# A decoder layer on one core: earlier expert weight pieces, last batch summed sooner, shares moved behind the token rows, a shorter start

**Profiler page.** One profiled execution on the slowest core, in us unless ns is written; L12 is line 12 of the kernel. 1 busy time (PEld: TensorE's weight loads), 2 busy tenths in 40 slices (PEclk: granted clock), 3 DMA queues, 4 the chain that ended last, 5 costly groups with the idle time before them and its releaser, 6 DMA issues. The chain is left out here.

```text
span 544.8 us, 11903 instructions
## 1 busy us (share of the span) xinstructions
PE 497.5 (91%) x4215; PEld 420.9 (77%) x4216; DVE 341.3 (63%) x743; ACT 321.8 (59%) x762; POOL 145.9 (27%) x145
## 2 busy tenths in 40 slices
PE   8989999999999999999999899998847999999970
PEld 4778888888898888888779777776735888888860
DVE  6166667666654666666558377776764666766654
ACT  4377777778625777777673178988214544455330
POOL 5610000003100000000000119999311555555530
PEclk9999999999999999999999899999759999999995
DMA  8512111111010112110000023444054545554427
GB/s 269 167 58 61 58 57 40 57 59 59 19 40 4 59 58 58 58 58 20 0 1 2 0 79 117 129 144 147 11 173 136 163 140 161 173 168 143 150 77 231
DMA packets 25043, 49.10 MB, mean 90 GB/s; under 512 B 2977, under 2 KB 12210, under 8 KB 25010
## 3 DMA queue, kind: packets, MB, share of 16 engines
q1 hardware_dynamic: 20434, 40.65, 23.7%
q0 software_dynamic: 2240, 6.04, 3.3%
q10 hardware_dynamic: 2336, 1.97, 1.2%
HBM read 42.48 MB, written 6.16 MB: 89 GB/s over the span
## 5 line engine op out<-in xcount | busy, mean ns | idle before, releaser
L715 PE MATMUL psum<-a_xt_hi,a_qk_hi 128*128 128x512 f32 x128 | 54.0, 422 | 0.0
L1446 POOL DMA_INDIRECT picks_dram<-x_wout,e_pick_row x23 | 38.7, 1684 | 53.1 <-DVE x_wout L1600 53.1
L627 DVE COPY a_weights_t<-psum 64x256 f32<-64x256 f32 x32 | 13.7, 427 | 60.6 <-PE psum L832 60.6
L715 PE MATMUL psum<-a_xt_hi,a_qk_lo 128*128 128x512 f32 x128 | 50.2, 392 | 0.0
L715 PE MATMUL psum<-a_xt_lo,a_qk_hi 128*128 128x512 f32 x128 | 50.0, 391 | 0.0
L1017 ACT ACTIVATE x_probs<-psum,x_neg_max 128x128 f32<-128x128 f32 x128 | 45.8, 406 | 6.3 <-DVE x_neg_max L1074 6.3
L1487 ACT ACTIVATE e_inner_hi<-psum 128x512 fp32r<-128x512 f32 x23 | 13.7, 597 | 57.9 <-PE psum L1662 57.9
L965 POOL MEMSET x_v_pad<- 128x1024 f32 x1 | 1.0, 952 | 167.5 <-POOLq L261 167.5
L1653 PE MATMUL psum<-expert_w_hi,e_x_hi 128*128 x92 | 38.3, 417 | 2.2 <-DVE e_x_lo L1578 2.2
L846 PE MATMUL psum<-a_weights_t,a_v 64*128 64x64 f32 x256 | 35.0, 276 | 3.4 <-issue 2.6
L986 POOL TENSOR_TENSOR expert_w_lo<-x_xn_t,expert_w_hi 128x1024 fp32r<-128x1024 f32 x16 | 37.7, 2358 | 1.3
(11 more groups left out here) (234 smaller groups left out, 1482.2 us busy)
## 6 DMA issues: line engine op xcount, KB each, us to landing
x_k_t<-in_expert_wo SPq DMA_DIRECT2D x23, 512.0 KB, 3.5
a_qk_raw<-in_wqk SPq DMA_DIRECT2D x32, 256.0 KB, 2.7
x_xn_t<-in_expert_w SPq DMA_DIRECT2D x16, 512.0 KB, 3.8
a_wv_raw<-in_wv SPq DMA_DIRECT2D x17, 256.0 KB, 2.8
xn_dram<-xn SPq DMA_DIRECT2D x2, 1024.0 KB
x_sb<-in_x SPq DMA_DIRECT2D x2, 512.0 KB, 4.8
x_k_t<-in_wo SPq DMA_DIRECT2D x1, 1024.0 KB, 10.1
x_v<-in_wo SPq DMA_DIRECT2D x1, 1024.0 KB, 12.6
```

The source lines that it names most:

```text
L627: dve.tensor_copy(weights_t[SEG:P, :, 0:2, :], t_ps[SEG:P, :, 0:2, :]).then_inc(wt_ready, 1)
L715: last = pe.matmul(out, pick_l(left[a], k), pick_r(right[b], k), start=start and n == 0, stop=n == 3 * KD - 1, skip_group_check=not start)
L1446: pool.indirect_dma_start(out=picks_dram, out_offset=bass.IndirectOffsetOnAxis(ap=pick_row[:, tile:tile + 1], axis=0), in_=y_rows[:, slot, ...
```

**Starting point.**

- runs: 544.30, 551.51, 555.57 us, median 551.51
- profiled execution: 546.6 us, span 544.8 us, mean granted clock 0.97
- busy: TensorE 497.5 us (91%), VectorE 341.3 (63%), ScalarE 321.8 (59%), GpSimd 145.9 (27%)
- one load of an expert weight piece (512 KB), from issue to landing: 3.8 us
- one subtraction that makes the low part of a piece (GpSimd, line 986): 2358 ns, 16 times

**Reference program.**

```python
x = x + delta_memory_attention(layernorm(x))        # 16 heads of 128, segments of 64, batches of 8
x = x + cross_attention(layernorm(x), ctx)          # 16 heads of 16, causal, over 128 context rows
x = x + experts(layernorm(x))

def experts(x):                                     # 8 experts, 256 -> 512 -> 256
    top_w, top_i = top_k(x @ gate, 2)
    share = softmax(top_w)
    return sum(share[k] * ((silu(x @ w0[top_i[k]]) * (x @ w1[top_i[k]])) @ wo[top_i[k]]) for k in range(2))
```

**Change tried.** At the start, ScalarE makes the high part of the first transposed block ahead of the first weight split and of the second block behind it, and TensorE runs 2 fillers instead of 8 before the first projection. In the second phase the first three expert weight pieces are loaded into `probs_t`, the buffer of the transposed weights, without waiting for the query projections; the first copies into `probs_t` wait until those pieces are split. Two norms instead of four run ahead of the last batch's sum, and the order around it shifts; fillers stand between the transposes of the router. In the third phase the shares of the two picks are worked out behind the token rows, one product moves from VectorE to GpSimd, and the first matmuls of a tile wait for the high part of the columns alone.

```diff
@@ attention_phase, ScalarE
+            transposed_x(0, [0])
             split_qk(0, 0, 0)
+            transposed_x(0, [1])
             split_wv(0, 0)
-            transposed_x(0)
             std_of(1)
@@ attention_phase, TensorE
             transpose_x(0)
-            keep_busy(8)
+            keep_busy(2)
             pe.wait_ge(xt_lo_ready, KD)
             project(0, 0, 0, False)
@@ cross_phase (EARLY = 3)
+    def raw_piece(n):
+        if n < EARLY:
+            return probs_t[:, n % 2, :, :].rearrange("p h t -> p (h t)")
+        return xn_t[:, n % 2, :]
+    def piece_loaded(n):
+        return w_loaded[n % 2 + (0 if n < EARLY else 2)]
@@ cross_phase, SyncE
-            sp.wait_ge(q_done, B // 2)
             for n in range(PIECES):
-                if n >= 2:
+                if n == EARLY:
+                    sp.wait_ge(q_done, B // 2)
+                if 2 <= n < EARLY or n >= EARLY + 2:
                     sp.wait_ge(w_split, n - 1)
-                sp.dma_start(xn_t[:, n % 2, :], c.expert_w[n // 2][:, ...]).then_inc(w_loaded[n % 2], 16)
+                sp.dma_start(raw_piece(n), c.expert_w[n // 2][:, ...]).then_inc(piece_loaded(n), 16)
@@ cross_phase, GpSimd
-                if n >= 2 and n % 2 == 0 and n // 2 + 1 < B:
-                    pad_values(n // 2 + 1)
+                if n >= EARLY + 1 and n % 2 == 0 and n // 2 < B:
+                    pad_values(n // 2)
@@ cross_phase, copy_weights of ScalarE and of VectorE
-                if u >= 2:
+                if u < 2:
+                    act.wait_ge(w_split, EARLY)
+                else:
                     act.wait_ge(pv_done, u // 2)
@@ cross_phase, VectorE
-            for b in range(HB):
+            for b in range(2):
                 layernorm(b)
             add_output(B - 1)
             dve.wait_ge(stats_made, B)
             dve.bn_aggr(c.meanvar[:, B - 1, :], c.stats[:, B - 1, :]).then_inc(var3_ready, 1)
-            for b in range(HB, B - 1):
+            for b in range(2, 6):
                 layernorm(b)
             dve.wait_ge(std3_ready, 2)
             dve.reciprocal(c.rstd[:, B - 1:B], c.std[:, B - 1:B]).then_inc(ln3_chain, 1)
+            layernorm(6)
             dve.wait_ge(ln3_chain, 2)
             layernorm(B - 1)
@@ cross_phase, ScalarE: std_of the last batch
-                if i == 1:
+                if i == 0:
@@ cross_phase, TensorE
                 transpose_xn(i)
                 if i > 0:
                     choose(i - 1)
+                if i in (1, 2):
+                    keep_busy(2, 3)
@@ expert_phase, GpSimd
+            pool.wait_ge(reached_ready, 1)
+            pool.tensor_tensor(in_tile[:, :, :], reached[:, :, :], pick_no[...], ALU.mult).then_inc(in_tile_ready, 1)
@@ expert_phase, VectorE
-            dve.wait_ge(ratio_ready, 1)
-            chained(dve.tensor_scalar(share[:, 1, :], ratio[:, :], 1.0, None, ALU.add))
-            chained(dve.reciprocal(share[:, 0, :], share[:, 1, :]))
-            chained(dve.tensor_tensor(share[:, 1, :], share[:, 0, :], ratio[:, :], ALU.mult))
             dve.wait_ge(counts_done, 1)
...
-            dve.tensor_tensor(in_tile[:, :, :], reached[:, :, :], pick_no[...], ALU.mult)
...
             dve.tensor_copy(owner[:, 0, :], owner_f[:, :]).then_inc(owner_known, 1)
+            dve.wait_ge(ratio_ready, 1)
+            chained(dve.tensor_scalar(share[:, 1, :], ratio[:, :], 1.0, None, ALU.add))
+            chained(dve.reciprocal(share[:, 0, :], share[:, 1, :]))
+            chained(dve.tensor_tensor(share[:, 1, :], share[:, 0, :], ratio[:, :], ALU.mult))
             chained(dve.tensor_copy(pick[:, :], invert_ps))
@@ expert_phase, TensorE
+            pe.wait_ge(in_tile_ready, 1)
             for n in range(PICKS):
...
                 if i == 0:
-                    pe.wait_ge(x_lo_ready, tile + 1)
+                    pe.wait_ge(x_ready, tile + 1)
                 for k in range(KD):
                     pe.matmul(h_ps[slot][i], x_hi[:, slot, k, :], c.expert_w_hi[:, cols], start=k == 0, stop=False)
                     pe.matmul(h_ps[slot][i], x_hi[:, slot, k, :], c.expert_w_lo[:, cols], start=False, stop=False)
+                    if i == 0 and k == 0:
+                        pe.wait_ge(x_lo_ready, tile + 1)
                     last = pe.matmul(h_ps[slot][i], x_lo[:, slot, k, :], c.expert_w_hi[:, cols], start=False, stop=k == KD - 1)
```

More of the change, by code:

```diff
@@ L444, in evacuate_values, with transposed_x @@
                 act.activation(v_sb[:, slot, 2 * part:2 * part + 2, :], v_ps, ACT.Copy).then_inc(v_ready, 1)
-            def transposed_x(half):
-                for k in range(KD):
+            def transposed_x(half, blocks=range(KD)):
+                for k in blocks:
                     act.wait_ge(xt_done, half * KD + k + 1)
@@ L871 @@
 PIECES = 2 * NE
+EARLY = 3
 CROSS_SCALE = 1.0 / float(HD) ** 0.5
@@ L925, in cross_phase @@
     xt3_done, xt3_ready, logits_done = sem("e_xt_done"), sem("e_xt_ready"), sem("e_logits_done")
-    w_loaded = [sem(f"e_w_loaded{i}") for i in range(2)]
+    w_loaded = [sem(f"e_w_loaded{i}") for i in range(4)]
     w_hi_ready, w_split = sem("e_w_hi_ready"), sem("e_w_split")
@@ L955, in _ @@
         def _(sp):
-            sp.wait_ge(q_done, B // 2)
             for n in range(PIECES):
-                if n >= 2:
+                if n == EARLY:
+                    sp.wait_ge(q_done, B // 2)
+                if 2 <= n < EARLY or n >= EARLY + 2:
                     sp.wait_ge(w_split, n - 1)
-                sp.dma_start(xn_t[:, n % 2, :], c.expert_w[n // 2][:, (n % 2) * PIECE:(n % 2 + 1) * PIECE]).then_inc(w_loaded[n % 2], 16)
+                sp.dma_start(raw_piece(n), c.expert_w[n // 2][:, (n % 2) * PIECE:(n % 2 + 1) * PIECE]).then_inc(piece_loaded(n), 16)
         @block.gpsimd
@@ L982, in _ @@
                 cols = slice(n * PIECE, (n + 1) * PIECE)
-                pool.wait_ge(w_loaded[n % 2], 16 * (n // 2 + 1))
-                pool.tensor_copy(c.expert_w_hi[:, cols], xn_t[:, n % 2, :]).then_inc(w_hi_ready, 1)
+                pool.wait_ge(piece_loaded(n), 16 * ((n if n < EARLY else n - EARLY) // 2 + 1))
+                pool.tensor_copy(c.expert_w_hi[:, cols], raw_piece(n)).then_inc(w_hi_ready, 1)
                 pool.wait_ge(w_hi_ready, n + 1)
-                pool.tensor_tensor(c.expert_w_lo[:, cols], xn_t[:, n % 2, :], c.expert_w_hi[:, cols], ALU.subtract).then_inc(w_split, 1)
-                if n >= 2 and n % 2 == 0 and n // 2 + 1 < B:
-                    pad_values(n // 2 + 1)
+                pool.tensor_tensor(c.expert_w_lo[:, cols], raw_piece(n), c.expert_w_hi[:, cols], ALU.subtract).then_inc(w_split, 1)
+                if n >= EARLY + 1 and n % 2 == 0 and n // 2 < B:
+                    pad_values(n // 2)
         @block.scalar
@@ L1094, in copy_weights @@
                 dve.wait_ge(t_done, u + 1)
-                if u >= 2:
+                if u < 2:
+                    dve.wait_ge(w_split, EARLY)
+                else:
                     dve.wait_ge(pv_done, u // 2)
@@ L1368, in expert_phase @@
     sem = c.sem
+    reached_ready, in_tile_ready = sem("e_reached_ready"), sem("e_in_tile_ready")
     route, diff_ready, ratio_ready = sem("e_route"), sem("e_diff_ready"), sem("e_ratio_ready")
@@ L1431, in _ @@
         def _(pool):
+            pool.wait_ge(reached_ready, 1)
+            pool.tensor_tensor(in_tile[:, :, :], reached[:, :, :], pick_no[:, :].unsqueeze(2).to_broadcast([P, PICKS, TILES]),
+                               ALU.mult).then_inc(in_tile_ready, 1)
             pool.wait_ge(xn_stored, 48)
@@ L1546, in _ @@
             chained(dve.tensor_tensor(at_row[:, :], rows, tile_of[:, :], ALU.subtract))
-            chained(dve.tensor_tensor(reached[:, :, :], tile_of[:, :].unsqueeze(2).to_broadcast([P, PICKS, TILES]),
-                                      tile_start[:, 0:TILES].unsqueeze(1).to_broadcast([P, PICKS, TILES]), ALU.is_equal))
-            dve.tensor_tensor(in_tile[:, :, :], reached[:, :, :], pick_no[:, :].unsqueeze(2).to_broadcast([P, PICKS, TILES]), ALU.mult)
+            dve.tensor_tensor(reached[:, :, :], tile_of[:, :].unsqueeze(2).to_broadcast([P, PICKS, TILES]),
+                              tile_start[:, 0:TILES].unsqueeze(1).to_broadcast([P, PICKS, TILES]), ALU.is_equal).then_inc(reached_ready, 1)
             for k in range(TOPK):
```

**Outcome.** The changed kernel took 544.95 us in the median of 22 runs (541.08 to 556.80), the kernel before 546.61 us in as many.

A forecast was written before the change was run, and what follows sets the result against it. TensorE was taken to bound the kernel almost everywhere; 3.5 + 2 + 1.0 + 0.4 - 0.4 = 6.5 us off the 551.5 median gave 545, moved to 544 us because the profiled run took 546.6; 80% between 537 and 551.

The forecast's parts named there:

- The start: Before the first projection: twelve of sixteen fillers go, the data then bind at about 12 us; saves 3.5 us.
- The norms: Norms before the routing: splitting ends some 11 us sooner, then TensorE's chain binds; 2 us gain, between 0 and 4.
- The routing: In the routing: the 0.53 us wait for the shares goes, a 0.54 us product leaves VectorE's chain; 1.0 us gain.
- The low part in the first tile: In the first expert tile: the 0.42 us of the low part is hidden; 0.4 us gain in the sum.
- The first copies of transposed weights: Second phase: copies wait for three splits, which with loads take about as long as the way there; 0.4 us loss.
- The way to a slower kernel: Third early piece holds up the cross attention by 5 us, clock drop in first projections eats 3.5 us; about 553 us.

**Why the prediction was right, and where its sum was not.**

The forecast was 544 us, and 544.95 us was measured, but two errors met there. The base was high: 551.5 us from three runs, where 22 runs gave 546.6. And the sum, 6.5 us, was too large against a measured 2.4 us. Taken from 546.6 the sum alone would have said 540. That 544 came within 1 us was luck.

The main cause of the measured outcome is the start; the rest of the change shows no gain of its own in time. With only ScalarE's order and the shorter filler run put into the kernel before, the ratio was 0.9916 [0.9890, 0.9943]; with everything but that it was 1.0013 [0.9987, 1.0038]; the whole change gave 0.9956 [0.9937, 0.9975].

- **The start, 3.5 us forecast: right.** The forecast said that fillers held the first projection and that with fewer of them the data would bind near 12 us. The first projection begins at 12.05 us instead of 15.61, and the data bind. What came last was the low part of the first weights (GpSimd done at 11.90 us), just behind that of the tokens (11.83 us), which the forecast had named. How much ScalarE's order adds to the shorter filler run was not measured. The clock stayed up over the 0.90 us in which TensorE waited, and the gain reached the end.
- **The norms, 2 us forecast, 1.26 measured.** The forecast said that GpSimd's splitting would end sooner, by some 11 us, and leave the norms alone, and that TensorE's chain would then bind. The mechanism was right: counted from the start of the phase the splitting ends 13 us sooner, four norms take 1.35 us instead of 4.20 once GpSimd no longer splits beside them, and TensorE's chain binds from then on. The Trainium skill, page "SBUF — State Buffer", section "SBUF: two separate sides", says that GpSimd shares a pair of ports with VectorE instructions in a two-port mode (and with those that have two inputs in SBUF, while GpSimd reads SBUF), and that whichever starts first holds the pair for its whole instruction. The rows fit this: 4.20 us for four norms beside the splitting, 1.35 us without it; in the trace of before the fourth norm ran until 386.59 us, the subtraction beside it until 386.45. The two groups of fillers that now stand in that chain, 1.11 us each, lengthened it: without them the same stretch was 13.13 us instead of 14.02.
- **The routing, 1.0 us forecast, about 0.5 measured to the token rows.** The forecast said that a wait of 0.53 us for the shares would go and that a product of 0.54 us would leave VectorE's chain. From ScalarE's first instruction of the third phase to the first gather of token rows it took 9.13 us instead of 9.60. The wait for the shares went as forecast. The product moved to GpSimd gave nothing: from the end of the comparison that feeds it to the first matmul on it took 1.77 us before and 1.86 us after. There it took 1.72 us instead of 0.54, and VectorE's first row comparison beside it 1.83 us instead of 1.22.
- **The low part in the first tile, 0.42 us: right.** Its making was to be hidden behind the first matmuls, which need the high part alone. From the first columns to the first expert matmul it took 0.99 us instead of 1.52.
- **The first copies of transposed weights, 0.4 us against the gain: the step that failed most.** The forecast said that three loads and splits take about as long as the way to these copies. They do, and so there is no margin: the third load can start only when the first split has freed its half, and it was 5.2 us from there to the third split in the profile of after, where a load had taken 3.8 from issue to landing in the median of the kernel before. The copy then waited 1.26 us, TensorE ran idle for 1.84 us, and the clock fell to 1.2 GHz from 321 to 325 us. From the start of the phase to the last weighting it took 74.79 us instead of 72.60, 2.19 us more. What the forecast lacked is the clock: in the kernel without the router's fillers, which up to there is the changed kernel, the copy waited 0.85 us and TensorE 1.42, the clock stayed up, and the stretch took 72.72 us, 0.1 us more than before. The way to a slower kernel that the prediction named, a third piece that holds up the cross attention, is this one; it had put 5 us on it. With two early pieces instead of three the stretch was back at 72.55 us; the time, 0.9952 [0.9929, 0.9975], is not told apart from that of three.
- **Not in the sum at all: 1.25 us from the first tile to the end.** The prediction had no term for where the clock would be low. Before, it was low from 389 to 407 us, mostly in the routing, where TensorE has little to do until about 403 us. With the fillers the low stretch ended at 404 us, and another came from 413 to 418 us, among matmuls that bound the time. Without the fillers that second stretch was gone and the way from the first tile to the end was 133.34 us instead of 134.63. The fillers were not all loss: without them the routing took 14.85 us instead of 13.67. In sum they cost 1.0 us from the last weighting to the end in these two profiles; in the time no gain without them is shown (0.9932 [0.9901, 0.9963]; the changed kernel gave 0.9956 and, repeated, 0.9931).

What stays open: why the third load comes late, and how often it does so, with the clock falling behind it, in runs without a profile (in three of the five profiles with three early pieces the clock fell); and how much of the 1 to 2 us between the changed kernel and the start alone, which the intervals hardly tell apart, each of the two losses makes. In four of the eight profiles of this study, in kernels with and without the new start, a further stretch at the lower clock lies between 28 and 37 us and adds about 1.5 to 3 us to the first phase; differences of one or two us between single profiles are therefore not safe unless several profiles agree on them.

**What to carry to other kernels.**

A transfer moved earlier into a borrowed buffer puts a deadline on the buffer's owner: sum load, split, reload and split up to the owner's first write, and where nothing is left over, borrowing one piece less is the safer choice (here it made the profiled stretch 2.2 us shorter, but not the median time). Fillers that are on the critical chain have to earn their own length, and they move the clock's low stretch in time: see what TensorE has to do where it lands. Where three runs of the kernel before differ by 2%, do not take the base from their median: here the profiled run (546.6 us) was near the median of 22, the median of three (551.5) was not.

**What the runs showed of the hardware.**

- The granted clock fell not only in long idle time: after 1.84 us of waiting in a stretch where TensorE was busy for 11.63 of 13 us, it was at the lower level (1.2 GHz) for about 3.5 us, and eight transposes took 1.97 us, where the eight ahead of them had taken 1.04. It did so in three profiles, after waits of 1.68, 1.84 and 1.99 us at the same place of the program; in a fourth, after a wait of 1.42 us there, it stayed at 2.4 GHz. Idle time alone does not tell: among the first tiles TensorE waited 1.93 us with and without the router's fillers, and the clock fell only with them.
- From the end of the first piece's split, which lets the third load start, to the third piece's own split it was 3.9 us in the kernel with the early pieces alone (316.11 to 319.98 us) and 5.2 us in the changed kernel (310.77 to 315.94), for the same 512 KB at the same place of the program; in the three other profiles with three early pieces it was 4.6, 5.0 and 5.3 us.
- A product of 128x368 took GpSimd 1.72 us, and VectorE's comparison of 128x1024 beside it 1.83 us in all five profiles with this product on GpSimd, against 1.22 in the three without. GpSimd's subtraction of 128x1024 takes 2.36 us, so an estimate for this product alone, by its elements, is 0.85 us; one after the other, 1.22 + 0.85 us, is near the 1.88 us in which both were done.
